# Moving GpSimd's lower parts of x by one tile, and one more half with scales from small passes, in a float32r graph layer kernel

### What does this kernel compute?

```python
node = h @ W1                                  # 8192 x 16, the scales of each row
hw = jnp.einsum('nc,kcf->nkf', h, W2)
x = jnp.einsum('nk,nkf->nf', node, hw)         # "mix", 8192 x 128
x = adj @ x
x = x + node @ b
return jax.nn.relu(x)
...
x = _layernorm(x + _L0_gnn_ref(x, adj, L0_gnn_W1, L0_gnn_W2, L0_gnn_b), axis=-1)
```

### What does the change do?

The half 2 (rows 1024 to 1535) gets its scales as halves 0 and 1 do: eight small matmuls of 32 columns write them upright to a bank, and VectorE adds upper and lower part with one reduction; before, VectorE turned them with four transposes and an add. The node values of half 2 for the bias are made one product step earlier. GpSimd makes the lower part of x of tile w + 8 in step w, where it made that of tile w + 9; in both kernels it comes after the fold of tile w + 1. VectorE writes the lower parts of the first node values at other steps.

```diff
-DIRECT = 2
+DIRECT = 3
...
-            return node_bank[min(h, DIRECT)]
+            return node_bank[min(h, 2)]
...
-                if w + 9 < TILES:
-                    lo_of_x(w + 9)
+                if 2 * HT <= w + 8 < TILES:
+                    lo_of_x(w + 8)
...
             def direct_scales(h):
 
                 dve.wait_ge(direct_done, h + 1)
+                if h >= 2:
+
+                    dve.wait_ge(scaled_done, KA * HT * (h - 1))
+                    dve.wait_ge(added, KV * HT * (h - 1))
...
-            node_lo_of.update({taken(8 + 3 * h) + 1: h for h in range(DIRECT)})
+            node_lo_of.update({taken(8 + 4 * h) + 1: h for h in range(DIRECT)})
...
-                if h > DIRECT:
+                if h >= 3:
 
                     pe.wait_ge(nT_hi_done, h)
                     pe.wait_ge(nT_lo_done, h)
+                if h > DIRECT:
                     pe.wait_ge(node_turned, P // SQ * (h - DIRECT))
```

### What does the profiler show before the change?

How to read it: one execution, slowest core, us unless ns; L and a number is a source line. 1 busy time by engine, 2 the same in 40 slices (tenths; PEclk the granted TensorE clock), 3 DMA queues, 4 the chain that set the end, 5 groups by cost and what they waited for, 6 DMA issues and landing times.

```text
span 909.8 us, 12935 instructions
## 1 busy us (share of the span) xinstructions
PE 899.9 (99%) x3994; PEld 739.6 (81%) x3994; DVE 855.2 (94%) x1417; ACT 726.2 (80%) x1261; POOL 285.3 (31%) x259
## 2 busy tenths in 40 slices
PE   9899999999999999999999999999999999999997
PEld 6688888888888888888888888888888888888886
DVE  7899999999989999999999989889999999999997
ACT  7888888887777777777778877777788788788785
POOL 5775655554424425342345242222000000000000
PEclk9999999999999999999999999999999999999999
DMA  8176776787887777787877777778999999999992
GB/s 329 27 273 252 283 291 254 265 308 268 321 308 298 292 307 296 288 301 284 313 280 305 289 289 296 299 279 340 401 374 414 407 400 402 410 395 402 415 406 85
DMA packets 44852, 283.04 MB, mean 311 GB/s; under 512 B 4976, under 2 KB 5488, under 8 KB 12016
## 3 DMA queue, kind: packets, MB, share of 16 engines
q1 hardware_dynamic: 42336, 278.09, 79.4%
q10 hardware_dynamic: 2448, 4.13, 1.2%
HBM read 278.00 MB, written 4.19 MB: 310 GB/s over the span
## 4 chain that ended last, share of the span: by engine, by line
PE 95%; DVE 2%; ACT 1%; issue 1%; DMA 0%; POOL 0%; SPq 0%; DVEq 0%; ACTq 0%
PE bank L869 25%; PE bank L864 25%; PE bank L866 25%; PE bank L822 6%; PE bank L828 6%; PE bank L823 6%; PE bank L921 1%; PE bank L780 1%; DVE lo_ring L553 1%; DVE part L603 1%; ACT hi_ring L462 0%; DMA acc_sb<-W 0%; PE bank L909 0%; DVE parts L571 0%; ACT o_sb L505 0%
## 5 line engine op out<-in xcount | busy, mean ns | idle before, releaser
L553 DVE TENSOR_TENSOR lo_ring<-a_ring,hi_ring 128x1024 fp32r<-128x1024 f32 x512 | 611.4, 1233 | 34.7 <-ACT hi_ring L462 33.2
L462 ACT CAST hi_ring<-a_ring 128x1024 fp32r<-128x1024 f32 x512 | 530.4, 1057 | 114.3 <-PE bank L869 113.8
L864 PE MATMUL bank<-hi_ring,mix_lo 128*128 128x512 f32 x1018 | 397.5, 390 | 0.0
L866 PE MATMUL bank<-hi_ring,mix_hi 128*128 128x512 f32 x1018 | 396.2, 389 | 0.0
L869 PE MATMUL bank<-lo_ring,mix_hi 128*128 128x512 f32 x1018 | 313.6, 389 | 0.2 <-DVE lo_ring L553 0.2
L869 PEld LDWEIGHTS bank<-lo_ring,mix_hi 128*128 128x128 f32 x1018 | 191.1, 188 | 40.4 <-DVE lo_ring L553 0.7
L866 PEld LDWEIGHTS bank<-hi_ring,mix_hi 128*128 128x128 f32 x1018 | 191.2, 188 | 39.2
L864 PEld LDWEIGHTS bank<-hi_ring,mix_lo 128*128 128x128 f32 x1018 | 191.1, 188 | 39.2
L370 POOL TENSOR_TENSOR scaled<-scaled 128x512 f32<-128x512 f32 x64 | 83.1, 1299 | 327.6 <-DVE lo_ring L553 321.9
L443 ACT ACTIVATE scaled<-bank,node 128x128 f32<-128x128 f32 x512 | 145.7, 371 | 20.5 <-PE bank L828 17.3
L603 DVE SCALAR_TENSOR_TENSOR part<-bank,node,part 128x128 f32<-128x128 f32 x384 | 105.1, 341 | 2.0 <-PE bank L828 1.4
(11 more groups left out here) (64 smaller groups left out, 281.9 us busy)
## 6 DMA issues: line engine op xcount, KB each, us to landing
a_ring<-adj SPq DMA_DIRECT2D x256, 1024.0 KB, 5.4
x_blk<-x_rows SPq DMA_DIRECT2D x16, 256.0 KB, 5.1
xT<-x_cols SPq DMA_DIRECT2D x15, 256.0 KB, 5.0
out<-o_sb ACTq DMA_DIRECT2D x15, 256.0 KB, 7.3
acc_sb<-W SPq DMA_DIRECT2D x4, 256.0 KB, 4.6
acc_sb<-first SPq DMA_DIRECT2D x1, 320.0 KB, 3.2
out<-o_sb ACTq DMA_DIRECT2D x1, 128.0 KB, 1.7
acc_sb<-b SPq DMA_DIRECT2D x1, 64.0 KB, 5.4
```

The lines of the kernel that those rows point to most:

```text
L462: nc.scalar.copy(hi_ring[:, x % RING], a_ring[:, i % AR, 2 * (x % 2):2 * (x % 2) + 2]).then_inc(hi_done, 1)
L553: nc.vector.tensor_tensor(lo_ring[:, x % RING], a_ring[:, i % AR, 2 * (x % 2):2 * (x % 2) + 2], hi_ring[:, x % RING], ALU.subtract).then_i ...
L864: nc.tensor.matmul(sums, mix_lo[:, slot(t + n)], hi_ring[:, s, n], start=(x == first[u] and n == 0), stop=False)
L866: nc.tensor.matmul(sums, mix_hi[:, slot(t + n)], hi_ring[:, s, n], start=False, stop=False)
```

### How fast was the old version?

| | us |
|---|---|
| median of 3 runs | 911.28 (910.82 to 913.27) |
| the profiled execution's own time | 911.52 |
| its span | 909.8 |
| TensorE matmul busy | 899.9 (99%) |
| TensorE weight load busy | 739.6 (81%) |
| VectorE busy | 855.2 (94%) |
| ScalarE busy | 726.2 (80%) |
| GpSimd busy | 285.3 (31%) |
| GpSimd idle until a lower part of adj by VectorE (L553), ahead of its folds (L370) | 321.9 |

### Did it help?

The edit cost 7.9% of the run time.

The changed kernel takes 983.81 us in the median (980.9 to 986.13) against 911.28 us: the ratio is 1.0792, with a 95% interval of 1.077 to 1.0814. The profiled execution has a span of 981.1 us, 71.3 us more than before.

What follows compares the result with a forecast made beforehand. The prediction took TensorE, busy 99% of the span, as the bound: 911.3 + 35 (halves 9 to 15) + 15 (halves 3 to 8) + 12 (clock) = 973, less some 5 for faster GpSimd: 968 us, range 947 to 984.

Steps and rivals of the forecast that it cites:

- TensorE limits, so that gaps add in full: Whole span: TensorE is busy 99% of it, so any new gap on it adds to the time in full.
- The gap at halves 9 to 15: Before the node passes of halves 9 to 15: TensorE stands 4.4 to 5.4 us each, seven halves, about 35 us.
- taken 5 us off the sum: Whole kernel: GpSimd runs somewhat faster while VectorE stands still, which takes some 5 us off.
- Halves 3 to 8: Node passes: a 2.5 us gap at half 8, 1 to 4 us each at halves 3 to 7, about 15 us together.
- The clock: Behind the gaps: slow matmuls, 1.5 us after the old 1.93 us gap; 12 us taken over twelve gaps, some maybe too short.
- The start: Start: removing the 1.93 us gap and 1.5 us slow clock, against 1.1 us of matmuls and a 1.7 us wait; counted zero.

### Why was the prediction right, and which term was too small?

The main cause is that TensorE's node passes (the two matmuls over 512 rows of x that make the node values of one half) now wait for the lower part of x. GpSimd makes the lower part of the last tile that they need one step later than before, behind a wait on VectorE and a fold (GpSimd's sum of the scaled results of a tile) that both come too late. With only that edit in the kernel before, the time was 980.3 us against 911.9 us (ratio 1.0744, 1.0729 to 1.0759); with only that edit taken out of the changed kernel, it was 911.75 us (ratio 0.9992, 0.9983 to 1.0002). Of the loss, about 49 us is waiting, and 22.5 us is the half clock behind the longer waits: with the gaps filled by spare matmuls the granted clock had a mean of 0.998 instead of 0.969, and the kernel took 961.3 us.

Point by point:

- **TensorE limits, so that gaps add in full: right.** TensorE was 99% busy, and 45.2 us of waits at the node passes (44.0 us in 13 and 1.2 us in one) came back in full, with the clock's loss on top. Why can nothing run ahead and catch up later? From half 9 on the fold waits for VectorE's lower part of the pair 6 places ahead of the one that TensorE is at, and the rings have six slots. So VectorE can't make that part before TensorE has used the pair just ahead of the node passes. The chain of upper part, lower part, fold and subtraction then starts only when TensorE is about to stand still.
- **The gap at halves 9 to 15, forecast at 4.4 to 5.4 us from the next fold of the old trace: right.** It was 4.32 us in each, 0.1 us under the lower end. The lower end holds since the subtraction took 0.45 us in the gap; beside a busy VectorE the old trace had it at 1.44 us. The forecast had counted 5 us per gap and taken 5 us off the sum for that, so 30 us, and 30.25 us were measured. With the lower part made ahead of the fold, the gap shrank to 2.3 us and the time to 944.2 us: fold 2.0 us, the wait on VectorE's part with the subtraction 2.3 us.
- **Halves 3 to 8, forecast at about 15 us together: right.** 0.23, 1.57, 2.89, 3.93, 2.81 and 2.35 us, 13.8 us. One reading behind it was not exact: the forecast had the fold wait for a pair 4 to 6 places ahead of the node passes at every half, and by the schedule in the code it is 2 at halves 3 and 4, 3 at half 5, 4 or 5 at halves 6 to 8, and 6 from half 9 on.
- **The clock, forecast at 12 us over twelve gaps: too small, and the term that failed.** It was 22.5 us. I took 1.5 us per gap from the one long gap of the old trace, where seven matmuls ran slowly after 1.93 us of idle time. After a gap of 4.32 us, fourteen matmuls ran about 0.43 us apart, from 338.28 to 343.99 us: 5.71 us for what takes 14 x 0.227 = 3.2 us, so 2.5 us. That gap is one of the dearer ones: the seven gaps of 4.32 us cost between 1.4 and 3.0 us each, 2.3 in the mean, and the four of 2.35 to 3.93 us cost 2.0 in the mean (6.5 us times the part of the clock that was not granted). I had counted some gaps as too short to matter, and of twelve only the one of 1.57 us was. With the gaps filled by spare matmuls the granted clock stayed at full speed and the time fell to 961.3 us.
- **The start, counted as zero: right for the start's own part of the change.** Four transposes less on VectorE did remove the gap of 1.93 us and its slow matmuls, and eight small matmuls and a few short waits took most of that back. With the start's part of the change alone, the ratio was 0.9992 with 1 inside its interval. In the changed kernel the late lower part delays the start too: a wait of 1.18 us, which had been forecast at 1.7 us, and the first matmul on adj at 43.64 us instead of 41.55.

That the time of 983.8 us fell at the upper end of the range of 947 to 984 us comes mostly from the clock term (10.5 us). Some 4 us more come from stopping and restarting (45.2 us of recorded waits against 49.4 us of lost time), which the forecast did not have: from the last matmul before a gap to the first behind it are 4.71 us where 0.23 is usual, so a recorded idle time of 4.32 us costs 4.48 us, and the next start behind it comes later too (0.34 us instead of 0.23 at full clock).

By the Trainium skill, "TensorE: Matmul & The Clock Gate", section "What's actually happening", the clock of 2.4 GHz is halved by a gate that follows how busy the engine was lately; the trace agrees, with a granted clock of 0.50 behind gaps of 4.32 us and 1.00 where spare matmuls filled them. The section "HAM oscillation — how this bites in real kernels" of the same page tells of a kernel that starts each tile cold after a wait and so pays for the change of clock many times; here this is seen at each half of x from half 5 on, and it was 22.5 us.

### What carries over to other kernels?

When work moves behind another wait on the same engine, look up in the old trace when that wait ends and when the first reader of the moved result starts: the difference is the new gap, and here it gave 4.4 to 5.4 us where 4.32 us came. If the wait is for something that lies as far ahead as a ring is deep, the engine that is ahead can't run ahead of it, and the gap comes back at every turn. Price each gap of TensorE with the slow matmuls behind it, and take that price as a mean over several gaps of about the same length, since here seven equal ones cost 1.4 to 3.0 us.

### What did the runs show of the hardware that I had not expected?

The length of the slow stretch differs between gaps, and even between equal ones: behind nearly the same gap at half 5 the changed kernel (2.89 us) had a granted clock of 0.62 over the next 4.5 us, and the kernel before with GpSimd's edit alone (2.81 us) 1.00. Behind 1.93 us of idle time seven matmuls were slow, behind one gap of 4.32 us fourteen. But equal gaps differ much. These are the 6.5 us behind two gaps of 4.33 us and 4.32 us of the changed kernel (start:end, length, TensorE's busy time, granted clock, DMA share, GB/s); the first ran 23 matmuls, the second 16:

```profile
446.38:452.88 6.50, 6.50 (x23) 0.78 0.86 323
...
552.57:559.07 6.50, 6.50 (x16) 0.54 0.24 101
```

Behind gaps of 0.93, 1.18, 1.57 and 1.77 us none was slow; behind that of 1.93 us and all seven of 2.3 us, in the kernel with the lower part made ahead of the fold, they were. In the changed kernel, after another gap of 2.81 us, the first few matmuls still ran at 0.39 us and only then at 0.63 us:

```profile
185.46 0.47 PE L785 MATMUL bank<-xT_lo,w_hl 128*128 128x512 f32 x1 [2.81 <-issue]
```

```profile
185.40:187.40 2.00, 1.95 (x7) 1.61 (x8) 1.50 (x2) 0.00 (x0) 0.42 (x1) 0.77 0.44 124
187.40:189.40 2.00, 2.00 (x6) 1.55 (x5) 0.00 (x0) 0.00 (x0) 0.00 (x0) 0.50 1.06 400
```

The first window behind the gap has a granted clock of 0.77, the second 0.50: the clock fell while TensorE was already busy again. So the length of a gap alone does not set its price, and a sum of such prices has an error that grows with the number of gaps.
